# Loading the inputs of an attention and expert kernel in order of use

## The diff under test

Context (with its columns up to 128 filled with zeros by the host), tokens, attention weights and constants are laid side by side in one row per partition, in order of use. Five transfers of 1,024 columns each (512 KB) on SyncE bring it, instead of eight on SyncE and three on ScalarE. Each user waits for the transfer in which its last column lies: with the widths below, the first five of the eight key pairs lie in the first, the other three and half of the query weights in the second. The constant of minus a half is set by GpSimd. Both banks of keys are copied half by ScalarE and half by VectorE, VectorE's first copy before the normalisation. ScalarE computes one exponential of a zero at the start. There are eight matmuls of zeros at the start instead of six, and two more between the key pairs of the two transfers. The second group of query products comes before the turn of the tokens.

```diff
--- before.py
+++ after.py
@@ -45,15 +45,25 @@
 BANK = 512
 
 
-CON = {}
+
+
+CHUNK = 1024
+FRONT = {}
 _at = 0
-for _name, _width in (("ident", P), ("minus_half", NT), ("b1", NU), ("br", NE), ("wr", NE),
-                      ("bo", D), ("b2", D), ("below", NE * NE)):
-    CON[_name] = (_at, _at + _width)
+for _name, _width in (("ctx", P), ("x", NT * D), ("wk", H * DH), ("ident", P), ("wq", H * DH), ("wv", H * DH),
+                      ("wo", H * DH), ("bo", D), ("b1", NE * FF // P), ("br", NE), ("wr", NE), ("b2", D),
+                      ("below", NE * NE)):
+    FRONT[_name] = (_at, _at + _width)
     _at += _width
-CON_W = _at
-
-WK, WQ, WV, WO = range(4)
+CHUNKS = -(-_at // CHUNK)
+FRONT_W = CHUNKS * CHUNK
+
+
+def chunk_with(name, end):
+
+    return -(-(FRONT[name][0] + end) // CHUNK)
+
+
 
 
 
@@ -81,7 +91,8 @@
 LOGITS_BANK, TURN_BANK, BIAS_BANK = 1, 1, 1
 
 TOP_PARTS = 12
-WARM = 6
+WARM = 8
+WARM_KEYS = 2
 
 
 DIRECT = (0,)
...
@@ -223,6 +234,10 @@
         acc_tile = [sem(f"acc_tile{t}") for t in range(NT)]
         out_done = [sem(f"out_done{t}") for t in range(NT)]
 
+        def front_needs(eng, name, end):
+
+            eng.wait_ge(in_front[chunk_with(name, end) - 1], 16)
+
         def raw_up(e):
             return w_raw[:, e, 0:FF]
 
@@ -270,10 +285,8 @@
 
         @block.sync
         def _(sp):
-            for i in (WK, WQ, WV, WO):
-                for half in range(2):
-                    cols = slice(half * FF, (half + 1) * FF)
-                    sp.dma_start(wa[:, i, cols], w_attn[i][:, cols]).then_inc(in_attn[i][half], 16)
+            for i in range(CHUNKS):
+                sp.dma_start(front[:, i * CHUNK:(i + 1) * CHUNK], front_in[i]).then_inc(in_front[i], 16)
             for e in range(NE):
                 sp.dma_start(w_raw[:, e, :], w_ffn[e]).then_inc(in_w[e], 16)
             for t in range(NT):
@@ -292,32 +305,32 @@
                 return nc.tensor.matmul(o, lo, rhs_hi, start=False, stop=stop)
 
 
+            def stay_busy(count):
+                for _ in range(count):
+                    nc.tensor.matmul(ps[:, 3, 0:P], zeros[:], zeros[:], start=True, stop=True)
+
             pe.wait_ge(warm_zero, 1)
-            for _ in range(WARM):
-                nc.tensor.matmul(ps[:, 3, 0:P], zeros[:], zeros[:], start=True, stop=True)
-
-
-            pe.wait_ge(in_ctx, 16)
-            pe.wait_ge(ctx_zero, 1)
-            for half in range(2):
-                pe.wait_ge(in_attn[WK][half], 16)
-                for n in range(4 * half, 4 * half + 4):
-
-                    mm = nc.tensor.matmul(ps[:, half, n % 4 * P:(n % 4 + 1) * P], wa[:, WK, n * P:(n + 1) * P],
-                                          ctx_sb[:], start=True, stop=True)
-                mm.then_inc(k_done, 1)
+            stay_busy(WARM)
+
+            for n in range(NP):
+                if n == 0 or chunk_with("wk", (n + 1) * P) > chunk_with("wk", n * P):
+                    if n > 0:
+                        stay_busy(WARM_KEYS)
+                    front_needs(pe, "wk", (n + 1) * P)
+                mm = nc.tensor.matmul(ps[:, n // BANK_PAIRS, n % 4 * P:(n % 4 + 1) * P], wk[:, n * P:(n + 1) * P],
+                                      ctx_sb, start=True, stop=True)
+                if n % BANK_PAIRS == BANK_PAIRS - 1:
+                    mm.then_inc(k_done, 1)
 
             def query_keys(g):
 
+                front_needs(pe, "wq", 2 * (g + 1) * P)
                 if g % 2 == 0:
-                    pe.wait_ge(in_attn[WQ][g // 2], 16)
-                if g == 0:
-                    pe.wait_ge(k_act, 2)
-                if g == 2:
-                    pe.wait_ge(k_dve, 2)
+                    pe.wait_ge(k_act, g // 2 + 1)
+                    pe.wait_ge(k_dve, g // 2 + 1)
                 for n in (2 * g, 2 * g + 1):
                     mm = nc.tensor.matmul(ps[:, 4 + g, n % 2 * PAIR:(n % 2 + 1) * PAIR],
-                                          wa[:, WQ, n * P:(n + 1) * P], k_bd[:, n, :], start=True, stop=True)
+                                          wq[:, n * P:(n + 1) * P], k_bd[:, n, :], start=True, stop=True)
                 mm.then_inc(a_done, 1)
 
             def scores(u):
@@ -341,33 +354,34 @@
 
             def values(half):
 
-                pe.wait_ge(in_attn[WV][half], 16)
+                front_needs(pe, "wv", 4 * (half + 1) * P)
                 for n in range(4 * half, 4 * half + 4):
                     mm = nc.tensor.matmul(ps[:, V_BANK + half, n % 4 * P:n % 4 * P + NK],
-                                          wa[:, WV, n * P:(n + 1) * P], ctx_sb[:, 0:NK], start=True, stop=True)
+                                          wv[:, n * P:(n + 1) * P], ctx_sb[:, 0:NK], start=True, stop=True)
                 mm.then_inc(v_done, 1)
 
             def fold_values(g):
 
-                pe.wait_ge(in_attn[WO][g // 2], 16)
+                front_needs(pe, "wo", 2 * (g + 1) * P)
 
                 pe.wait_ge(v_read, 2 if g == 0 else 4)
                 if g == 2:
                     scores_read(pe, 1)
                 for n in (2 * g, 2 * g + 1):
                     mm = nc.tensor.matmul(ps[:, VWT_BANKS[g], n % 2 * PAIR:(n % 2 + 1) * PAIR],
-                                          wa[:, WO, n * P:(n + 1) * P], v_bd[:, n, :], start=True, stop=True)
+                                          wo[:, n * P:(n + 1) * P], v_bd[:, n, :], start=True, stop=True)
                 mm.then_inc(vwt_done, 1)
 
             query_keys(0)
-
-            pe.wait_ge(in_con, 16)
+            query_keys(1)
+
+            front_needs(pe, "ident", P)
             pe.wait_ge(xn1_done, 1)
             for t in range(NT):
                 mm = nc.tensor.transpose(ps[:, X1T_BANK, t * P:(t + 1) * P], xn1[:, t, :], ident)
             mm.then_inc(x1t_done, 1)
-            for g in range(1, NG):
-                query_keys(g)
+            query_keys(2)
+            query_keys(3)
             scores(0)
             scores(1)
             scores(2)
...
@@ -540,18 +555,18 @@
 
         @block.scalar
         def _(act):
-            act.dma_start(ctx_sb[:, 0:NK], ctx_t).then_inc(in_ctx, 16)
-            act.dma_start(xin[:], x_nat).then_inc(in_x, 16)
-            act.dma_start(con[:], consts).then_inc(in_con, 16)
+
+            act.wait_ge(warm_zero, 1)
+            nc.scalar.activation(spare[:], zeros[:, 0:1], ACT.Exp)
 
             def round_weights(e):
                 act.wait_ge(in_w[e], 16)
                 nc.scalar.activation(high_up(e), raw_up(e), ACT.Copy).then_inc(w_hi_done, 1)
 
             act.wait_ge(k_zero, 1)
-            act.wait_ge(k_done, 1)
-            for half in range(2):
-                nc.scalar.activation(block_half(k_bd, 0, half), pair_half(0, half), ACT.Copy).then_inc(k_act, 1)
+            for bank in range(2):
+                act.wait_ge(k_done, bank + 1)
+                nc.scalar.activation(block_half(k_bd, bank, 0), pair_half(bank, 0), ACT.Copy).then_inc(k_act, 1)
             for g in range(NG):
                 act.wait_ge(a_done, g + 1)
                 nc.scalar.activation(a_hi[:, g * BW:(g + 1) * BW], ps[:, 4 + g, 0:BW], ACT.Copy,
...
@@ -683,9 +699,8 @@
 
             nc.vector.memset(zeros[:], 0.0).then_inc(warm_zero, 1)
 
-            nc.vector.memset(ctx_sb[:, NK:P], 0.0).then_inc(ctx_zero, 1)
             nc.vector.memset(k_bd[:], 0.0).then_inc(k_zero, 1)
-            dve.wait_ge(in_x, 16)
+            front_needs(dve, "x", NT * D)
             tiles = tuple(range(NT))
 
             def x_rows(t):
@@ -695,13 +710,15 @@
                 return ps[:, PV_BANKS[t], 0:D]
 
             statistics_of(x_rows, tiles, ln1, ln1_step, 0, var1_done)
+            def second_halves(bank):
+                dve.wait_ge(k_done, bank + 1)
+                nc.vector.tensor_copy(block_half(k_bd, bank, 1), pair_half(bank, 1)).then_inc(k_dve, 1)
+
+            dve.wait_ge(k_zero, 1)
+            second_halves(0)
             dve.wait_ge(rstd1_done, 1)
             normalise(xn1, x_rows, tiles, ln1, xn1_done)
-
-            dve.wait_ge(k_done, 2)
-            dve.wait_ge(k_zero, 1)
-            for half in range(2):
-                nc.vector.tensor_copy(block_half(k_bd, 1, half), pair_half(1, half)).then_inc(k_dve, 1)
+            second_halves(1)
             for g in range(NG):
                 dve.wait_ge(a_hi_done, g + 1)
                 cols = slice(g * BW, (g + 1) * BW)
...
@@ -866,16 +884,17 @@
         def _(pool):
             def rsqrt(ln, tiles, var_done, count, signal):
                 t0, t1 = tiles
+                pool.wait_ge(half_done, 1)
                 pool.wait_ge(var_done, count)
                 nc.gpsimd.tensor_tensor(ln["rstd"][:, t0:t1, 0], ln["var"][:, t0:t1, 0], minus_half[:, t0:t1],
                                         ALU.pow).then_inc(signal, 1)
 
+            nc.gpsimd.memset(minus_half[:], -0.5).then_inc(half_done, 1)
             nc.gpsimd.memset(v_bd[:], 0.0).then_inc(v_zero, 1)
             nc.gpsimd.memset(e_sb[:, :, HJ:HJP], 0.0).then_inc(pads_done, 1)
```

(43 more changed lines are left out.)

## The program it belongs to

```python
def layer(x, context):
    n1 = layernorm(x)
    q, k, v = n1 @ Wq.T, context @ Wk.T, context @ Wv.T      # 16 heads of 64
    attn = softmax(einsum("bihd,bjhd->bhij", q, k) * 64 ** -0.5)
    x = x + einsum("bhij,bjhd->bihd", attn, v).reshape(...) @ Wo.T + bo
    n2 = layernorm(x)
    logits = n2 @ W_router + b_router
    w = softmax(logits limited to their top 2)
    y = sum(w[:, e] * (relu(n2 @ W1[e] + b1[e]) @ W2[e] + b2[e]) for e in range(8))
    return x + y
```

## The kernel as it stood

| | |
|---|---|
| measured, three runs | 68.34 us (68.27 to 69.0) |
| the profiled execution's own time | 67.69 us |
| its span, slowest core (all: 63.8 to 66.2) | 66.2 us |
| TensorE busy, and matmul instructions | 54.3 us (82%), 420 |
| ScalarE busy | 34.5 us (52%) |
| VectorE busy | 29.8 us (45%) |
| GpSimd busy | 13.9 us (21%) |
| chain that ended last: TensorE, DMA, VectorE, issue | 65%, 11%, 8%, 5% |
| moved by DMA | 6.95 MB |

### Profiler output for the unedited kernel

The page is one execution under the profiler, slowest core; times in us unless marked ns, Lnnn a source line. Parts: engine busy times, 40 slices in busy tenths (PEclk is TensorE's granted clock), DMA queues, the critical chain, the costliest instruction groups (busy, mean ns, idle before and its releaser), DMA issues.

```text
span 66.2 us, 1494 instructions; the slowest of 8 cores (63.8 to 66.2 us)
## 1 busy us (share of the span) xinstructions
PE 54.3 (82%) x420; PEld 52.1 (79%) x420; DVE 29.8 (45%) x76; ACT 34.5 (52%) x86; POOL 13.9 (21%) x19
## 2 busy tenths in 40 slices
PE   1968313999999989999999999999999999997000
PEld 1948211998999789999999899999899999996000
DVE  1603105937898999831358875005703030312200
ACT  0000922252799889085698889982466666630000
POOL 4400007000004542430092651770000000000000
PEclk9999999559999999999999999999999999999999
DMA  0598999999999940000000000000000000000120
GB/s 0 129 305 171 236 366 346 275 310 339 339 339 364 344 186 32 0 0 0 0 10 0 0 0 0 0 10 0 0 0 0 0 5 0 0 10 0 41 41 2
DMA packets 3032, 6.95 MB, mean 105 GB/s; under 512 B 464, under 2 KB 976, under 8 KB 3024
## 3 DMA queue, kind: packets, MB, share of 16 engines
q1 hardware_dynamic: 2592, 6.42, 29.9%
q10 hardware_dynamic: 432, 0.43, 2.9%
HBM read 6.72 MB, written 0.13 MB: 104 GB/s over the span
## 4 chain that ended last, share of the span: by engine, by line
PE 65%; DMA 11%; DVE 8%; issue 5%; ACT 1%; SPq 1%; DVEq 0%; ACTq 0%
PE ps L489 22%; DMA wa<-in_w_attn 11%; PE ps L416 7%; PE ps L290 6%; PE ps L468 6%; PE ps L319 5%; PE ps L292 5%; PE ps L291 5%; PE ps L391 4%; DVE least L717 3%; DVE ssum L734 2%; DVE e_sb L721 1%; SPq L276 1%; PE ps L367 1%; PE ps L425 1%
## 5 line engine op out<-in xcount | busy, mean ns | idle before, releaser
L642 ACT ACTIVATE h<-ps,con 128x256 f32<-128x256 f32 (+1 forms) x40 | 16.3, 432 | 8.5 <-PE ps L292 6.9
L489 PE MATMUL ps<-w_raw,h 128*128 128x128 f32 x128 | 19.5, 275 | 0.1
L489 PEld LDWEIGHTS ps<-w_raw,h 128*128 128x128 f32 x128 | 16.9, 191 | 0.3 <-issue 0.3
L850 DVE SCALAR_TENSOR_TENSOR acc<-ps,rw,acc 128x128 f32<-128x128 f32 x16 | 4.7, 344 | 11.1 <-PE ps L489 11.1
L290 PE MATMUL ps<-x_hi,w_hi 128*128 128x256 f32 x24 | 8.8, 365 | 0.0
L884 POOL TENSOR_TENSOR w_lo<-w_raw,w_hi 128x512 fp32r<-128x512 f32 x5 | 6.4, 1274 | 4.6 <-ACT w_hi L549 4.6
L292 PE MATMUL ps<-x_hi,w_lo 128*128 128x256 f32 x24 | 6.7, 281 | 0.0
L291 PE MATMUL ps<-x_lo,w_hi 128*128 128x256 f32 x24 | 6.7, 280 | 0.0
L891 POOL TENSOR_TENSOR e_sb<-e_sb,rinv 128x616 f32<-128x616 f32 x3 | 3.6, 1216 | 12.5 <-DVE rinv L741 12.5
L319 PE MATMUL ps<-k_bd,wa 128*128 128x154 f32 x16 | 3.8, 409 | 2.4 <-DMA wa<-in_w_attn 2.4
L468 PE MATMUL ps<-x,w_raw 128*128 128x128 f32 x32 | 5.6, 287 | 0.1
(11 more groups left out here) (84 smaller groups left out, 85.3 us busy)
## 6 DMA issues: line engine op xcount, KB each, us to landing
w_raw<-in_w_ffn SPq DMA_DIRECT2D x8, 512.0 KB, 13.2
wa<-in_w_attn SPq DMA_DIRECT2D x8, 256.0 KB, 7.7
con<-in_consts ACTq DMA_DIRECT2D x1, 249.0 KB, 7.6
xin<-in_x_nat ACTq DMA_DIRECT2D x1, 128.0 KB, 4.3
out_n<-acc SPq DMA_DIRECT2D x2, 64.0 KB, 2.7
ctx_sb<-in_ctx_t ACTq DMA_DIRECT2D x1, 38.5 KB, 3.8
```

The costliest lines, as they stand in the source:

```text
L489: mm = nc.tensor.matmul(ps[:, bank, t * P:(t + 1) * P], h32[:, r, t * P - c0:(t + 1) * P - c0], w_raw[:, e, FF + k * P:FF + (k + 1) * P], ...
L642: nc.scalar.activation(h32[:, j % RING, 0:c1 - c0], ps[:, UP_BANKS[j % len(UP_BANKS)], 0:c1 - c0], ACT.Relu, bias=b1_v[:, u:u + 1]).then_i ...
L850: nc.vector.scalar_tensor_tensor(acc[:, t, :], ps[:, Y_BANKS[e % len(Y_BANKS)], t * P:(t + 1) * P], rw[:, t, e:e + 1], acc[:, t, :], ALU.mult,
```

## Timing with the edit

The edit saved 6.2% of the run time.

Over the undisturbed executions the changed kernel takes 0.938 of the time before (95% interval 0.923 to 0.953): about 64.1 us against 68.3. Two of its four executions (64.09 and 64.33 us) are behind that ratio, while in the other two, the profiled one of 68.34 us and one of 68.23 us, core 7 ran some 4 us behind all others, so that the median of all four is 66.28 us and I read the other seven cores of the profile. Their spans, 60.4 to 62.9 us, are like those of all cores in the two executions behind the ratio (59.9 to 62.8 us). The forecast was 66.0 us with 64.9 to 67.4 as the range: the direction held, the size did not.

What follows compares the result with a forecast made beforehand. It took transfer waits to bound the kernel until the first scores, then nearly all TensorE. Scores about 2.5 us sooner, cut to 2.3 us for other cores, off 68.34 gave 66.0 us, range 64.9 to 67.4 us.

Steps and rivals of the forecast that it cites:

- The arrival of the data: Before the scores: two transfers bring 1.05 MB by 6.8 us; five key pairs start about 5.0 us, last three 7.3.
- What follows the first query product: TensorE up to the scores: old work without the 1.1 us token wait, 4.0 to 4.5 us; scores at 12.1 to 12.6.
- The other cores: Cores besides the slowest one shown may gain less, so 2.3 us instead of about 2.5 us is taken off.
- What follows the scores: From the scores to the end, all hangs on TensorE's order and moves along with the earlier scores, about 2.5 us sooner.
- The strongest way to no gain: Before the scores: second transfer lands at 9.5 us instead of 7.3, granted clock falls to half; time 68.6 us.

## Review

### Why the prediction missed the size

**The main cause.** The scores start 3.0 us sooner in the mean of the cores (14.85 to 11.81 us), by two things together: the query products begin 1.9 us sooner, as their weights, the key copies and rstd are ready, and they and the turn of the tokens take 1.2 us less, as TensorE runs them at full speed (a pass below is one matmul instruction of the profile: twelve query passes take 1.74 us at that speed and took 2.78 to 3.15 us on six of eight cores before). The time is that of the slowest core, and the latest start of the scores moved from 15.91 us to 13.33 us on the seven cores that are compared.

Taken out of the changed kernel one at a time, against 0.938 with all: without the five transfers and GpSimd's own constant it took 65.70 us, 0.967 of before, so these are worth 2.0 us; without the added matmuls of zeros 0.961, worth 1.6 us; without the split copies, early table load and earlier second group, but with three more matmuls of zeros ahead of the query products, 64.79 us, 0.952, worth 1.0 us. From the intervals of both ratios these differences are uncertain by some 1.3, 1.6 and 1.2 us (an estimate), so only the first is clear of noise by the times alone. The second is borne out by the speed of the passes and by the zeros alone (0.987). The worth of the third is not shown: without those parts the scores started at 11.8 us in the mean, as with them. The five transfers with GpSimd's constant and nothing else took 66.54 us, the median of four executions, where five cores of the profiled one were slow in the query products; yet one of the four took 64.13 us, so the loading alone can give the whole gain, but did not do so reliably.

**The arrival of the data: right on core 4, and in part by luck.** I put the first five key pairs at 5.0, the last three at 7.3, their end at 8.1 and the normalised tokens at 8.0 us. Measured: 5.02, 7.24, 8.08 and 7.96 us, and query products from 7.92 us. But core 4 was the first of all cores to use the second transfer. In the mean of seven cores the last three key pairs started at 7.9 and the query products at 8.7 us, and on core 7 they started at 11.63 and 13.04 us. Reading arrival off the bytes moved took no account of later transfers' bytes going ahead.

**What follows the first query product: the step that failed.** I carried over what TensorE did between the first query product and the scores as 4.0 to 4.5 us, at the durations of before. These held a penalty: on core 4, after the idle stretches from 7.3 to 9.7 and 10.5 to 11.6 us the granted clock was 0.50 from 12 to 14 us, and twelve passes took 3.06 us, where cores that kept their speed took 1.74 to 1.84. The change fills those stretches with work and zeros. Measured from the first query product to the scores on core 4: 3.23 us, with a new wait of 0.77 us for the third transfer in it, which the forecast did not have. Scores start at 11.15 us, not 12.1 to 12.6. That it is a matter of speed is shown with no data moved: seven matmuls of zeros more in the idle stretches and two more at the start of the old kernel took twelve passes from 3.12 to 1.94 us on core 0 and the time to 0.987 (0.980 to 0.994). The Trainium skill, TensorE: Matmul & The Clock Gate, "What's actually happening", says that the throttled state is the default and activity releases it. The trace agrees: on core 4 after, the sixteen passes of zeros at the start took 3.76 us, 0.24 each, and the four between the keys 0.61 us, 0.15 each. The forecast gave a gain of 2.3 us and 4.2 were measured; of the 1.9 us between them 1.0 to 1.4 are in this step, and the rest is of the size of the two terms below (0.2 us for other cores, 0.7 us behind the scores).

**The matmuls of zeros and the engines' parts: no term in my sum.** The copies entered only as an arrival time, and the added matmuls of zeros not at all. Without any of the loading they gave 2.3 us together (0.967).

**The other cores: the wrong sign.** "Other cores may gain less" took 0.2 us off. The metric is the slowest core, and the cores with late data had most to gain. Core 6 started its keys at 7.38 us, took 3.75 us for them instead of 2.02, and started scores at 15.91; after, 5.39, 1.35 + 0.91 and 11.90 us, 4.0 us sooner. (1.35 and 0.91 us are the ten and the six key passes of the two transfers.) That the late cores decide is shown by the constant set by GpSimd alone: core 2's scores came 2.8 us sooner, core 6's 0.2, and the time only to 0.991 (0.982 to 1.001).

**What follows the scores: nearly right.** I let it move along unchanged; it became 0.7 us shorter (50.1 to 49.5 us, from unrounded means), 0.3 of it in the last store's landing. On core 4, the slowest before, the store's landing alone became 1.7 us shorter (3.9 to 2.2 us). The cause was not tried.

**The strongest way to no gain: it happened, on one core.** I named a second transfer that lands at 9.5 us, a fall of the clock to half after that idle stretch, and 68.6 us. On core 7 of the profiled execution the second transfer landed at 11.49 us after 3.22 us of idle TensorE, the granted clock was 0.50 from 11 to 17 us, scores started at 17.39 us and the time was 68.34 us; in a second of the four executions core 7 was again 4 us behind, at 68.23 us. So where the late transfer comes, the change gains nothing, and the added zeros do not bridge a wait of that length. The reason that I gave was wrong, though: with 0.21 MB moved by 3.3 us, as before, and 171 and 236 GB/s from there on, 1.05 MB would have moved by 7.4 us and not by 9.5, and on core 7 1.05 MB had moved by 6.7 us. On the seven other cores the keys of that transfer started at 7.24 to 9.07 us, and the record of the granted clock stayed at 1.00 until the scores, though core 5 ran its sixteen key passes in 2.48 and 1.49 us where core 0 took 1.35 and 0.91. What makes the second transfer late on one core is open.

### What to carry to other kernels

A duration read beside an idle stretch of TensorE is not the duration of the work: compare the same instructions on a core that did not idle before carrying it into a sum, and price the idle stretch twice, as wait and as lost speed. When the slowest of several cores is timed, read each core's arrival times; a cure for the core that is shown may leave the late ones as they are, and an arrival read from bytes moved can be wrong by microseconds on one core. A few matmuls of zeros in a wait are cheap to try: they gave 0.9 us alone here, and did not help the core whose transfer came 3.2 us late.

### What was not expected of the hardware

- With the old transfers, the first data came late on exactly one core of each neighbouring pair (0 and 1, 2 and 3, 4 and 5, 6 and 7), in all five profiled kernels that have them: keys started at 4.9 to 5.9 us on one and at 6.7 to 7.9 us on the other, with two queues as with one. With five transfers of 512 KB in rows of 4 KB, the latest of 32 cores in four profiles started at 6.4 us, although the first transfer brings more than context and half of the key weights (512 against 295 KB). The lateness did not vanish: in each of the four one core got its second transfer late and used it only at 8.90, 10.40, 10.65 or 11.63 us (cores 6, 7, 1 and 7). Whether the longer rows, the contiguous source or the smaller number of transfers does this was not separated. The Trainium skill, Trainium Architecture — The Big Picture, "The hierarchy (trn2)", says that such a pair shares one HBM stack; the pairing in the traces agrees with that, and no run here shows where the two meet.
- The granted clock in the records and the speed of the matmuls did not always fall together: with the loading alone, core 3 has a granted clock of 1.00 from 12 to 13 us and six passes in that us, where full speed gives ten. The Trainium skill, TensorE: Matmul & The Clock Gate, "Seeing it yourself", warns that the recorded events of this clock have been observed to be unreliable. The pass's own duration (0.15 us from start to start against 0.26, from 1.74 and 3.1 us for twelve) was the surer sign.
- The same sixteen key passes took from 2.0 to 3.8 us before, and the idle time ahead of them does not explain it: cores 0 and 7 began them at 4.93 and 5.04 us after 0.55 and 0.67 us of idling and took 2.02 and 3.72 us. What decides it is open. VectorE's normalisation took 0.60 us when GpSimd's addition did not run beside it and 0.83 when it did (core 4, after and before).
